# A third score buffer for the last eighteen score halves, taken from the projections' PSUM banks

**Trace summary.** The page is one execution under the profiler, slowest core; times in us unless marked ns, Lnnn a source line. Parts: engine busy times, 40 slices in busy tenths (PEclk is TensorE's granted clock), DMA queues, the critical chain, the costliest instruction groups (busy, mean ns, idle before and its releaser), DMA issues.

```text
span 1844.7 us, 35426 instructions; the slowest of 8 cores (1821.7 to 1844.7 us)
## 1 busy us (share of the span) xinstructions
PE 1700.5 (92%) x11696; PEld 1027.2 (56%) x11696; DVE 723.3 (39%) x1655; ACT 559.6 (30%) x1072; POOL 262.6 (14%) x345
## 2 busy tenths in 40 slices
PE   2799999999989999989999999889999999998965
PEld 0234456756656566646666566546666566655554
DVE  0555424443333333334333333333433334334443
ACT  3444023333222223222332333222332233223332
POOL 3000201121111111120112111020111111120001
PEclk9999999999999999999999999999999999999997
DMA  9990457796866776694865865794865875694444
GB/s 149 169 168 6 59 77 119 101 134 79 99 88 85 112 95 91 89 134 67 117 86 87 119 94 90 83 132 70 112 84 84 123 91 86 98 124 75 79 84 69
DMA packets 429917, 180.23 MB, mean 98 GB/s; under 512 B 316464, under 2 KB 424112, under 8 KB 425392
## 3 DMA queue, kind: packets, MB, share of 16 engines
q0 software_dynamic: 116688, 85.55, 37.0%
q1 hardware_dynamic: 308960, 75.63, 29.3%
q10 hardware_dynamic: 4096, 16.79, 3.7%
HBM read 154.35 MB, written 33.55 MB: 102 GB/s over the span
## 4 chain that ended last, share of the span: by engine, by line
PE 69%; DMA 14%; DVE 6%; issue 5%; ACT 3%; SPq 1%; ACTq 0%; DVEq 0%; another core or an unknown queue 0%; POOL 0%; POOLq 0%
PE pj L382 36%; PE pj L394 19%; DMA pp<-pp 13%; PE Ob L508 5%; PE S L496 5%; DVE negm L597 2%; ACT pp L718 2%; DMA xn<-xb 2%; PE S L433 1%; DVE xn L537 1%; DVE xn L539 1%; SPq L840 1%; DVE S L595 1%; PE pj L400 1%; ACT pp L659 0%
## 5 line engine op out<-in xcount | busy, mean ns | idle before, releaser
L382 PE MATMUL pj<-xn,wr 128*128 128x512 bf16 x3840 | 892.6, 384 | 14.7 <-DVE xn L539 14.7
L382 PEld LDWEIGHTS pj<-xn,wr 128*128 128x128 bf16 x3840 | 371.9, 99 | 440.7 <-issue 49.3
L718 ACT ACTIVATE pp<-S,negm 128x1024 bf16<-128x1024 f32 (+7 forms) x384 | 330.7, 863 | 671.1 <-DVE negm L601 418.0
L394 PE MATMUL pj<-wfs,xn 128*128 128x256 bf16 x4096 | 478.9, 274 | 0.2
L394 PEld LDWEIGHTS pj<-wfs,xn 128*128 128x128 bf16 x4096 | 400.3, 98 | 68.3 <-issue 1.7
L597 DVE TENSOR_REDUCE negm<-S 128x1 f32<-128x1024 f32 (+7 forms) x384 | 350.8, 913 | 222.0 <-PE S L496 193.0
L812 POOL DMA_DIRECT2D out<-gt x128 | 110.5, 863 | 1098.6 <-DVE gt L625 1095.7
L625 DVE SCALAR_TENSOR_TENSOR gt<-Ob,rcp,gt 128x128 f32<-128x128 f32 x256 | 89.8, 351 | 381.1 <-PE Ob L508 353.5
L508 PE MATMUL Ob<-vt,pp 128*128 128x128 bf16 x2176 | 169.4, 221 | 64.1 <-DMA pp<-pp 50.4
L508 PEld LDWEIGHTS Ob<-vt,pp 128*128 128x128 bf16 x2176 | 142.2, 99 | 115.8 <-issue 80.0
L496 PE MATMUL S<-kT,qT 128*128 128x512 bf16 (+3 forms) x640 | 166.0, 351 | 25.5 <-ACT pp L718 23.9
(11 more groups left out here) (72 smaller groups left out, 421.5 us busy)
## 6 DMA issues: line engine op xcount, KB each, us to landing
wr<-wkqv POOLq DMA_DIRECT2D x120, 256.0 KB, 7.5
xn<-xb POOLq DMA_DIRECT2D x16, 1024.0 KB, 74.7
out<-xsel ACTq DMA_DIRECT2D x128, 128.0 KB, 3.0
wfs<-wf POOLq DMA_DIRECT2D x64, 256.0 KB, 9.9
out<-gt POOLq DMA_DIRECT2D x128, 128.0 KB, 4.0
pp<-pp SPq DMA_TRANSPOSE x384, 4.0
wfs<-wkqv POOLq DMA_DIRECT2D x2, 1024.0 KB, 69.4
kT<-wkqv POOLq DMA_DIRECT2D x1, 512.0 KB, 74.6
```

What stands on the lines that cost most here:

```text
L382: m = nc.tensor.matmul(dst[:, :], w[:, 128 * ch:128 * ch + 128], xn[:, ts, ch, :], start=(k == 0 and no == 0), stop=(k == 3 and no == 7))
L394: m = nc.tensor.matmul(dst, xn[:, tb // 4, ch, 128 * (tb % 4):128 * (tb % 4) + 128], wfs[:, 256 * ch:256 * ch + 256], start=(ch == 0), sto ...
L718: nc.scalar.activation(probs(n, k0, k1), S[:, 1024 * (n % 2):1024 * (n % 2) + k1 - k0], AF.Exp, bias=negm[:, top:top + 1], scale=1.0, accu ...
```

**Timings so far.**

- time, median of 3 runs: 1852.09 us (1849.07 to 1853.06)
- the profiled execution's own time: 1846.26 us
- its span (slowest core, core 1): 1844.7 us
- spans of the 8 cores: 1821.7 to 1844.7 us
- TensorE matmul busy: 1700.5 us (92%)
- VectorE busy: 723.3 us (39%)
- ScalarE busy: 559.6 us (30%)
- chain that ended last: PE / DMA / DVE / ACT: 69% / 14% / 6% / 3%

**Reference program.**

```python
xn = _layernorm(x, axis=-1)              # x: 4 x 2048 x 4096
q, k, v = heads(xn @ Wq.T + bq), heads(xn @ Wk.T + bk), heads(xn @ Wv.T + bv)   # 32 query, 16 key/value heads of 128
scores = jnp.einsum('bgkqd,bkld->bgkql', q, k) * SCALE
w = jax.nn.softmax(jnp.where(causal, scores, -jnp.inf), axis=-1)
s = jnp.einsum('bgkql,bkld->bgkqd', w, v)
base = jnp.einsum('bsd,od->bso', xn, base_W)
inc  = sum over the top 2 of 8 experts of (xn @ lora_A[e]) * weight[e] @ lora_B[e]
g = _silu(base + inc * SCALING)
out = x + s * g
```

**Modification.** From half `THREE` on (the last 18 halves, that is the last 12 steps of the last head) the halves take three score buffers in turn: the two of before, and one that is made of the first two of the projections' three banks. The three banks become one PSUM tensor `pjs`, so that a buffer of 1024 columns can lie over two of them. The last 8 base tiles keep to the third bank, and the last Q tiles of the last head to the first two. The half that first takes the third buffer waits until the last tiles in those two banks have been read. The function that lays out `ORDER` reckons with the new distance between a half and the one that must be out of its buffer.

```diff
+THREE = NHALF - 18
+def slot_of(n):
+    return n % 2 if n < THREE else (n - THREE + 2) % 3
+
+def slot_before(n):
+    return n - 2 if n < THREE else n - 3 if n > THREE else -1
...
     def free_for(n):
-        steps = [... for m in (pt_older[n - 2] if n >= 2 else []) for q in ptt_older[m] + [m - NT]]
+        old = slot_before(n)
+        steps = [... for m in (pt_older[old] if old >= 0 else []) for q in ptt_older[m] + [m - NT]]
         for t in range(max(steps + [-1]) + 1):
             put_needed(("O", t))
-        if n >= 2:
-            t = step_of_half(n - 2)
-            put_needed(("X", t, n - 2 - halves_of(t)[0][0]))
+        if old >= 0:
+            t = step_of_half(old)
+            put_needed(("X", t, old - halves_of(t)[0][0]))
...
     def begin(tile):
         b = last.index(min(last))
+        if tile[0] == "F" and base_no(*tile[1:]) >= NF - 8:
+            b = 2
+        elif tile[0:3] == ("Q", NH - 1, 1):
+            b = last.index(min(last[:2]))
...
-        pj = [en(nc.psum_tensor("pj%d" % b, [128, 512], F32)) for b in range(3)]
+        pjs = en(nc.psum_tensor("pj", [128, 1536], F32))
+        pj = [pjs[:, 512 * b:512 * b + 512] for b in range(3)]
...
+        def scores(n):
+            return pjs[:, 0:1024] if slot_of(n) == 2 else S[:, 1024 * slot_of(n):1024 * slot_of(n) + 1024]
...
                     if n < 2:
                         E.wait_ge(sem["mid_done"], 4)
+                    elif n == THREE:
+                        for tile in LEFT:
+                            wait_bank(tile)
                     else:
-                        E.wait_ge(sem["exp_done"], n - 1)
-                    slot = S[:, 1024 * (n % 2):1024 * (n % 2) + 1024]
+                        E.wait_ge(sem["exp_done"], slot_before(n) + 1)
+                    slot = scores(n)
```

More of the change, by code:

```diff
@@ L132, in put_item @@
         elif it[0] == "S":
-            clock = max(clock, exp_end.get(halves_of(it[1])[it[2]][0] - 2, 0.0) + 0.2)
+            clock = max(clock, exp_end.get(slot_before(halves_of(it[1])[it[2]][0]), 0.0) + 0.2)
             clock += (halves_of(it[1])[it[2]][2] - halves_of(it[1])[it[2]][1]) / 2400.0
@@ L162, in free_for @@
     def free_for(n):
-        steps = [step_of_half(q) for m in (pt_older[n - 2] if n >= 2 else []) for q in ptt_older[m] + [m - NT]]
+        old = slot_before(n)
+        steps = [step_of_half(q) for m in (pt_older[old] if old >= 0 else []) for q in ptt_older[m] + [m - NT]]
         for t in range(max(steps + [-1]) + 1):
             put_needed(("O", t))
-        if n >= 2:
-            t = step_of_half(n - 2)
-            put_needed(("X", t, n - 2 - halves_of(t)[0][0]))
+        if old >= 0:
+            t = step_of_half(old)
+            put_needed(("X", t, old - halves_of(t)[0][0]))
     n = 8
@@ L200, in build_order @@
                 free_for(first + 1)
-                at = max(clock, exp_end.get(first - 1, 0.0) + 0.3)
+                at = max(clock, exp_end.get(slot_before(first + 1), 0.0) + 0.3)
                 soon.append((at, ("S", s, 1)))
@@ L246, in count_order @@
                 end(it[1])
-    return ends, bank, prev
+    return ends, bank, prev, holder[:2]
 def build_program():
@@ L267, in build_program @@
     ORDER = build_order()
-    ENDS, BANK, PREV = count_order(ORDER)
+    ENDS, BANK, PREV, LEFT = count_order(ORDER)
     with ExitStack() as stack:
@@ L314, in build_program @@
         Ob = en(nc.psum_tensor("Ob", [128, 512], F32))
-        pj = [en(nc.psum_tensor("pj%d" % b, [128, 512], F32)) for b in range(3)]
+        pjs = en(nc.psum_tensor("pj", [128, 1536], F32))
+        pj = [pjs[:, 512 * b:512 * b + 512] for b in range(3)]
         Tb = pj[2]
-        Tb16 = Tb.bitcast(BF16)
+        Tb16 = pjs.bitcast(BF16)[:, 2048:3072]
         sums, sqs = S[:, 1024:1536], S[:, 1536:2048]
@@ L357, in tensor_program, with wait_bank @@
         def tensor_program(E):
-            def wait_bank(tile):
-                old = PREV[tile]
+            def wait_bank(old):
                 if old is not None and old[0] == "F":
@@ L376, in proj_piece @@
                 if k == 0:
-                    wait_bank(tile)
+                    wait_bank(PREV[tile])
                 chunks = ring_chunks(k) if tile[1] > 0 else range(8 * k, 8 * k + 8)
@@ L587, in vector_program @@
                     both = len(halves_of(s)) == 2
-                    row = S[:, 1024 * (n % 2):1024 * (n % 2) + k1 - k0]
+                    row = scores(n)[:, 0:k1 - k0]
                     c = 3 * (s % 4)
@@ L593, in vector_program @@
                     if h == both:
-                        diag = S[:, 1024 * (n % 2) + k1 - k0 - 128:1024 * (n % 2) + k1 - k0]
+                        diag = scores(n)[:, k1 - k0 - 128:k1 - k0]
                         nc.vector.tensor_add(diag, diag, maskn[:, :]).then_inc(sem["masked"], 1)
@@ L717, in scalar_program @@
                     top = c + 2 if len(halves_of(s)) == 2 else c
-                    nc.scalar.activation(probs(n, k0, k1), S[:, 1024 * (n % 2):1024 * (n % 2) + k1 - k0], AF.Exp,
+                    nc.scalar.activation(probs(n, k0, k1), scores(n)[:, 0:k1 - k0], AF.Exp,
                                          bias=negm[:, top:top + 1], scale=1.0,
```

**After the run.** The edit saved 1.3% of the run time.

| | before | after |
|---|---|---|
| median, 4 runs each | 1850.58 us | 1828.39 us |
| profiled span, slowest core | 1844.7 us (core 1) | 1827.4 us (core 4) |
| granted clock of the cores | 0.978 to 0.987 | 0.982 to 0.990 |

The ratio is 0.9872, with a 95% interval of 0.9843 to 0.9901: 23.7 us faster by the ratio, 18.3 to 29.1 by the interval.

A forecast was written before the change was run, and what follows sets the result against it. TensorE's path sets the end: 17.2 us of waits for the exp plus 7.7 us of slow matmuls give at most 24.9 us, half counted as gain, 12 us, from 1850.58 us measured before; forecast 1840 us, range 1829 to 1849 us.

The forecast's parts named there:

- The prediction's ceiling: From about 1768 us to the last score at 1829 us: at most 17.2 us waits plus 7.7 us slow matmuls, 24.9 us.
- I count half of the gain: 12 us: Last stretch of TensorE's path: of at most 24.9 us to take away, 12 us counted as gained.
- what gives back: Base tiles sharing one bank, 1.07 us from last matmul, mostly hidden; part of the wait moving to value products.
- value products would wait for their transposes in place of the scores: TensorE's value products meet transposes sooner after the exp; part of the wait moves there, or all in the 1858 us case.
- base tiles in one bank would wait for tanh and product: Base tiles' single bank: each waits for reads of the one before, 1.07 us from its last matmul, mostly hidden.
- the order around it worse: Slower case: value products wait as scores did, single bank adds 1.07 us to some six tiles; 1858 us, slower 0.09.
- 6 x 1.28 = 7.7 us: Base halves behind the six waits: each runs slow, 3.19 us where the next takes 1.91; 7.7 us in all.

**Why the prediction was right in kind and wrong in size.**

The mechanism was read rightly. Where the projections have run out, TensorE stood still in each of six cycles until ScalarE's exp had read a score buffer, 17.2 us in all, and matmuls behind such waits ran at a lower clock. The change took all of that. It shows in the changed part of the last head, called the stretch here: from VectorE's maximum in step 19 to the scaling of the last value product, 67.9 us before and 46.5 after by the median of the cores, so 21.4 us of the 23.7 us (18.3 to 29.1) that the whole kernel gained. Between the scores of step 20 and those of step 31 the granted clock was 1.00 in place of 0.85, and no wait for an exp was left.

The prediction's ceiling, 17.2 us of waits and 7.7 of slow matmuls, was 24.9 us, and most of it was gained. On the slowest cores the 17.2 us went, and with them a wait of 2.0 us for VectorE that the prediction had not counted; the slow matmuls gave back some 5.4 us; 2.8 us of other waits came in their place. That makes 21.8 us, where the window measured 21.6.

The step that failed is "I count half of the gain: 12 us": it left some 13 us of its ceiling to what gives back, and the waits that came in the place of the old ones are 2.8 us. It rested on two things.

- That value products would wait for their transposes in place of the scores. They do, but only in the old order of the items. With the third buffer alone and the old order, value products waited 5.8 us for transposes and 3.9 us for VectorE, and the stretch was 11.9 us shorter, near the 12 us of the forecast and in part by its mechanism. The change also lays out the order anew, because its layout function knows of the third buffer, and there the waits of value products for transposes are 0.4 us (those for VectorE 1.7).
- That base tiles in one bank would wait for tanh and product, 1.07 us each, mostly hidden. They wait 0.7 us in all.

The main cause of the measured outcome is thus that two changes came at once, the third buffer and a new order, and that each gains. The third buffer with the old order shortens the stretch by 11.9 us, the new order with two buffers by 9.4, both together by 21.4 of 67.9 us. The prediction named the order only as a danger ("the order around it worse") and did not price it. Its mechanism lies in two moves. The second half's scores are sent ahead of a base half of 1.91 us and not behind it; since the exp of either half waits for the maximum over both, even the first half's exp starts sooner, 2.9 us after its scores in place of 4.1 in the one step that was compared (24). And three value products stand one place later, so that TensorE reaches them when the transpose, or VectorE's reading of the bank, that they wait for is further on. On top of the buffer the first move gave 5.7 us, the second 3.3, by kernels with one of them alone; both figures are rough, as the cores of these kernels differ by 4 to 5 us.

What a wait costs besides its own length was sized at 6 x 1.28 = 7.7 us, one slow base half for each wait. That was too much: four base halves were slow, by 5.4 us in all; the one behind the shortest wait, of 1.63 us, was not, and behind the last wait there is none. With five of the waits filled by matmuls of no use three of the slow halves went from some 3.1 to 1.91 us and the stretch was 3.7 us shorter, with buffers and order as before; the whole kernel's ratio was 1.0001 (0.9965 to 1.0036). The Trainium skill says the same of the direction (page "TensorE: Matmul & The Clock Gate", section "The HAM clock gate": the throttled clock is the default, and activity releases it); the two levels are its 1.2 and 2.4 GHz, and the trace agrees with 3.62 against 1.91 us for the same 16 matmuls.

The gain comes from each wait, not from the switch: with the third buffer (and the new order) for the last 6 halves alone, four of the six waits stayed, 11.4 us of them, and the stretch was 6.1 us shorter.

Why a wait on TensorE is worth its full length: the items behind it did not pass it. The Trainium skill states that matmuls start and complete in program order ("PSUM — Partial Sum Buffer", section "Engine vs sequencer instructions"). The traces agree: behind the waits of some 2.9 us the base half started only after the scores, with no wait of its own.

What stays open: why the two gains add almost exactly (9.4 + 11.9 against 21.4 us), and whether the single bank would cost more if less work stood between two base tiles. No kernel was run for either.

**What to carry to other kernels.**

When a diff touches a function that lays out the order of the work, print the order of both kernels and price the moves as a second change; here they were worth nearly as much as the buffer (9.4 against 11.9 us). Here a further buffer that took a wait away moved the next consumer forward into its own wait, and the gain was whole only when what feeds that consumer was sent earlier and the consumer put later. Where one engine's idle time and its slow clock are both on the path, take both as the ceiling, and cut it only by waits that the rows price.

**What the runs showed of the hardware.**

Matmuls of no use gave TensorE its higher clock back: with 12 of them, 2.75 us, in the place of most of a wait, the next base half took 1.91 us, where after the bare waits of 2.87 to 2.95 us it took 3.06 to 3.19 on the slowest core. The stretch was 3.7 us shorter, the whole kernel no faster. Not every wait of TensorE was followed by slow matmuls: after one of 1.63 us the base half took 1.91 us on all eight cores of the kernel before. In the changed kernel, with TensorE busy for 32.56 of 36.70 us by its records, the granted clock was 1.00 over that window.
